# A two-layer graph network: the degree row is loaded inside the gather, and the degree scaling is spread over other work

**Trace summary.** How to read it: one execution, slowest core, us unless ns; L and a number is a source line. 1 busy time by engine, 2 the same in 40 slices (tenths; PEclk the granted TensorE clock), 3 DMA queues, 4 the chain that set the end, 5 groups by cost and what they waited for, 6 DMA issues and landing times. The chain is left out here.

```text
span 3607.2 us, 57675 instructions
## 1 busy us (share of the span) xinstructions
PE 2799.1 (78%) x19480; PEld 2039.3 (57%) x19480; DVE 2187.2 (61%) x5549; ACT 1121.7 (31%) x2254; POOL 1568.5 (43%) x1595
## 2 busy tenths in 40 slices
PE   3732788886997888838469993289999977997998
PEld 2630555553584555527468992177777765765554
DVE  6926766553353334346768655688888744886544
ACT  1302233331340111103213332244444413334554
POOL 1020777772006777712014335577777752341000
PEclk9755899998998999968679996589999997997999
DMA  5214445543025555444423336744444342111000
GB/s 155 98 43 144 127 157 165 176 159 95 0 72 186 164 165 165 148 152 140 157 79 92 95 94 205 253 126 132 123 130 130 114 147 88 49 41 37 21 26 25
DMA packets 233273, 421.95 MB, mean 117 GB/s; under 512 B 32391, under 2 KB 173885, under 8 KB 227279
## 3 DMA queue, kind: packets, MB, share of 16 engines
q0 software_dynamic: 68544, 186.80, 18.0%
q1 hardware_dynamic: 149302, 169.92, 14.1%
q10 hardware_dynamic: 15196, 62.19, 4.6%
HBM read 314.87 MB, written 103.92 MB: 116 GB/s over the span
## 5 line engine op out<-in xcount | busy, mean ns | idle before, releaser
L1217 POOL DMA_INDIRECT scr<-xn_table,src_i x476 | 453.3, 952 | 183.8 <-issue 157.6
L1217 POOL DMA_INDIRECT scr<-h_table,src_i x364 | 347.9, 956 | 316.8 <-issue 313.1
L1217 POOL DMA_INDIRECT xnT<-xn_table,src_i x364 | 361.8, 994 | 233.0 <-issue 225.8
L1058 PE MATMUL psum<-scr 128*128 128x128 f32 (+1 forms) x3360 | 344.3, 257 | 57.9 <-issue 55.1
L1058 PEld LDWEIGHTS psum<-scr 128*128 128x128 f32 (+1 forms) x3360 | 322.8, 154 | 96.8 <-issue 70.6
L2883 POOL DMA_INDIRECT scr<-xn_table,scr x112 | 120.6, 1077 | 256.2 <-PE psum L2959 173.1
L1065 DVE SCALAR_TENSOR_TENSOR agg<-psum,agg 128x256 f32 (+1 forms) x182 | 88.9, 489 | 232.0 <-PE psum L1052 177.0
L4083 PE MATMUL psum<-scr 128*128 128x512 f16 (+2 forms) x1197 | 209.0, 329 | 16.6 <-ACT scr L4021 9.8
L837 ACT ACTIVATE scr<-scr,agg 128x128 f16<-128x128 f16 x510 | 186.0, 397 | 90.1 <-DVE scr L820 83.0
L715 ACT ACTIVATE agg<-psum 128x392 f16<-128x392 f32 x240 | 118.9, 497 | 280.7 <-PE psum L742 279.7
L753 PE MATMUL psum<-scr,agg 128*128 128x512 f16 x735 | 198.3, 390 | 0.9 <-DVE agg L685 0.9
(11 more groups left out here) (508 smaller groups left out, 6228.8 us busy)
## 6 DMA issues: line engine op xcount, KB each, us to landing
adjacency_table<-agg ACTq DMA_DIRECT2D x15, 1568.0 KB, 6.1
scr<-adjacency_table ACTq DMA_DIRECT2D x15, 1568.0 KB, 7.5
expert_results<-scr SPq DMA_DIRECT2D x56, 256.0 KB, 3.1
scr<-xnT_table SPq DMA_DIRECT2D x98, 128.0 KB, 2.7
xnT<-xnT_table SPq DMA_DIRECT2D x2, 5376.0 KB, 22.8
agg<-in_L_ffn_W SPq DMA_DIRECT2D x16, 512.0 KB, 9.0
scr<-xn_table,src_i POOLq DMA_INDIRECT x476
x_table<-scr SPq DMA_DIRECT2D x14, 512.0 KB, 3.4
```

Of the source, the lines that this page charges most:

```text
L1058: last = pe.matmul(bank[b][:, s, :], lhs, hot_tile(hot_b, t), start=(t == 0 and n == 0), stop=(t == CT - 1 and n == pieces - 1))
L1217: g.indirect_dma_start(out=rows[:, u, t, :], out_offset=None, in_=table, in_offset=bass.IndirectOffsetOnAxis(ap=index(t), axis=0)).then_in ...
```

**Old kernel.**

- time, median of 3 runs: 3618.07 us (3616.83 to 3621.19)
- profiled execution: its time, and its span: 3609.09 us, 3607.2 us
- PE / PEld busy: 2799.1 us (78%) / 2039.3 us (57%)
- DVE, ACT, POOL busy: 2187.2 us (61%), 1121.7 us (31%), 1568.5 us (43%)
- mean granted clock of PE: 0.879 of full speed
- DMA: 421.95 MB, mean 117 GB/s

**Reference program.**

```python
def _gcn_conv(x, W, row, col, n_nodes):
    xl = x @ W.T
    deg = jax.ops.segment_sum(ones, col, num_segments=n_nodes)
    dis = jnp.where(deg > 0, deg ** (-0.5), 0.0)
    norm = dis[row] * dis[col]
    msg = xl[row] * norm[:, None]
    return jax.ops.segment_sum(msg, col, num_segments=n_nodes)

h = relu(batchnorm(_gcn_conv(x, W1, row, col, n_nodes)))
h = batchnorm(_gcn_conv(h, W2, row, col, n_nodes))
gnn = relu(h + x)
...
k, v = inst_norm(k), inst_norm(v)
dots = einsum('bhnd,bhne->bhde', k, v)
out = einsum('bhnd,bhde->bhne', q, dots) / n
mix = einsum('bnf,cf->bnc', out, Wout) + bout
x = x + gnn + mix
```

**Change tried.** The load of the `dis` row moves into the gather: ScalarE issues it in the last dense turn, into the buffer that held the adjacency tiles. The dense turns are spread over 3 chunks fewer, so that the last ones have none. The first aggregate is no longer multiplied as a whole; `first_conv` multiplies each unit of 512 or 384 nodes one step before TensorE takes it, and GpSimd clears `agg[:, 2, :]` after the last multiplication. `gather_second` and `fold_attention` become one block, in which the two halves of the second aggregate are multiplied between VectorE's steps of the fold. Semaphores are cleared and given back after `first_conv` and `gather_second`, where it was after `gather_first` and `fold_attention`.

```diff
+TAIL = 3
...
# Dense.__init__
-        self.of_chunk, spent, share = [[] for _ in range(n_chunks)], 0.0, sum(costs) / (n_chunks - 1)
+        of_chunks = n_chunks - 1 - (TAIL if keeps else 0)
+        self.of_chunk, spent, share = [[] for _ in range(n_chunks)], 0.0, sum(costs) / of_chunks
+        self.dis_loaded = c.sem(name + "_dis_loaded") if keeps else None
         for t, cost in enumerate(costs):
-            self.of_chunk[min(int(spent / share), n_chunks - 1)].append(t)
+            self.of_chunk[min(int(spent / share), of_chunks)].append(t)
...
+    def load_dis(self, a):
+        a.dma_start(self.c.agg[:, 2, :], self.c.dis_row.partition_broadcast(P)).then_inc(self.dis_loaded, 16)
...
     def scalar(self, a, t):
+        if t == self.n_turns - 1 and self.kept:
+            a.wait_ge(self.sliced, self.dt * self.SLICES)
+            for b in range(2):
+                a.wait_ge(self.kept[b], 16 * len(range(b, self.dt, 2)))
+            self.load_dis(a)
...
# StoredDense
-            self.of_chunk[t * (n_chunks - 1) // self.n_turns].append(t)
+            self.of_chunk[t * (n_chunks - 1 - TAIL) // self.n_turns].append(t)
+        self.dis_all = adjacency.rearrange("p a h n -> p (a h n)").bitcast(F32)
+        self.dis_loaded = c.sem(name + "_dis_loaded")
...
+    def load_dis(self, a):
+        a.dma_start(self.dis_all, self.c.dis_row.partition_broadcast(P)).then_inc(self.dis_loaded, 16)
...
+        if t == self.n_turns - 1:
+            a.wait_ge(self.sliced, DT)
+            self.load_dis(a)
...
# gather_first
         def _(sp):
             sp.wait_ge(kept, 16)
-            sp.dma_start(c.agg[:, 2, :], c.dis_row.partition_broadcast(P)).then_inc(dis_loaded, 16)
 
         def _(v):
             v.tensor_copy(c.m0.rearrange(flat), side.sums)
-            v.wait_ge(dis_loaded, 16)
-            for k in range(2):
-                v.tensor_tensor(c.agg[:, k, :], c.agg[:, k, :], c.agg[:, 2, :], ALU.mult)
...
# first_conv
         def _(g):
+            g.wait_ge(by_dis, 2 * NS)
             g.memset(c.agg[:, 2, :], 0.0)
...
                 for h, (t0, nt) in enumerate(HALVES):
+                    pe.wait_ge(by_dis, s * 2 + h + 1)
...
+            def scale(s, h):
+                acc = c.agg[:, 0:2, columns(s, h)]
+                v.tensor_tensor(acc, acc, c.agg[:, 2:3, columns(s, h)].broadcast_to([P, 2, HALVES[h][1] * P]), ALU.mult
+                                ).then_inc(by_dis, 1)
+
             def turn(s, last_step):
                 for h, (t0, nt) in enumerate(HALVES):
+                    if not last_step:
+                        scale(s + 1, h)
...
+            v.wait_ge(c.dis_loaded, 16)
+            for h in range(2):
+                scale(0, h)
...
# gather_second
         def _(sp):
-            sp.dma_start(dis_all, c.dis_row.partition_broadcast(P)).then_inc(done, 16)
-            sp.dma_start(c.wsum_parts, c.agg[0:3, 2, :]).then_inc(done, 16)
-            sp.wait_ge(done, c.constants.at(64))
+            sp.dma_start(woutT.rearrange("p a b -> p (a b)"), c.turned_part("L0_mix_Wout", PAIRS * D)).then_inc(folds, 16)
+            sp.dma_start(wq[:], c.inp["L0_mix_Wqkv"][0:PAIRS * P, :].rearrange("(q p) n -> p q n", p=P)).then_inc(folds, 16)
+            sp.dma_start(c.wsum_parts, c.agg[0:3, 2, :]).then_inc(stored, 16)
+            sp.wait_ge(stored, 16)
 
         def _(v):
-            v.wait_ge(done, c.constants.at(64))
-            for k in range(2):
-                v.tensor_tensor(c.agg[:, k, :], c.agg[:, k, :], dis_all, ALU.mult)
+            v.tensor_tensor(dots[:], ..., ALU.add).then_inc(added, 1)
+            v.wait_ge(added, 1)
+            v.scalar_tensor_tensor(dots[:], ...).then_inc(vec, 1)
+            v.wait_ge(dense.dis_loaded, 16)
+            v.tensor_tensor(c.agg[:, 0, :], c.agg[:, 0, :], dense.dis_all, ALU.mult)
+            v.wait_ge(pe_done, 1)
+            v.tensor_copy(t_sb[:], ...).then_inc(vec, 1)
+            v.tensor_tensor(c.agg[:, 1, :], c.agg[:, 1, :], dense.dis_all, ALU.mult)
+            v.wait_ge(pe_done, 2)
+            v.tensor_copy(c.m0[:], c.psum[:, 2, :].rearrange("p (k d) -> p k d", d=D))
...
# build
-            if phase in (gather_first, fold_attention, second_norm):
+            if phase in (first_conv, gather_second, second_norm):
                 core.give_back_sems()
```

More of the change, by code:

```diff
@@ L703, in add_halves, with alone @@
             v.tensor_tensor(c.small1[:], c.small1[:], c.psum[:, 7, D:2 * D], ALU.add).then_inc(self.halves, 1)
-    def scalar(self, a, t):
+    def load_dis(self, a):
+        a.dma_start(self.c.agg[:, 2, :], self.c.dis_row.partition_broadcast(P)).then_inc(self.dis_loaded, 16)
+    def alone(self, a):
+        if self.kept:
+            self.load_dis(a)
+    def scalar(self, a, t):
+        if t == self.n_turns - 1 and self.kept:
[3 more added lines that the diff above has]
+            self.load_dis(a)
         if t >= self.nb:
@@ L721, in scalar @@
                         ).then_inc(self.kept[tile % 2], 16)
[L723 to L726, removed]
     def tensor(self, pe, t):
@@ L919, in scalar @@
             self.load(a, tile + 1)
-    def scalar_last(self, a):
-        pass
+        if t == self.n_turns - 1:
+            a.wait_ge(self.sliced, DT)
+            self.load_dis(a)
     def vector(self, v, t):
@@ L1242, in _ @@
                         side.scalar(a, *step)
-                if dense:
-                    dense.scalar_last(a)
             with a.Else():
                 side_alone(a, side.scalar)
+                if dense:
+                    dense.alone(a)
         @block.sync
@@ L1853, in gather_first @@
     c.constants.end(16)
-    dis_loaded = c.sem("conv1_dis_loaded")
+    c.dis_loaded = dense.dis_loaded
     with c.nc.Block() as block:
@@ L1935, in first_conv @@
     loaded, ready, kept = c.constants.sem, c.sem("conv1_h1_ready"), c.sem("conv1_h1_kept")
+    by_dis = c.sem("conv1_unit_by_degrees")
     def columns(s, h):
@@ L2156, in gather_second @@
     rest = rows.rearrange("p a b c -> p (a b c)")[:, 0:2 * (ET - FIRST)].bitcast(F32)
-    dis_all = c.scr[:, SCR - NP:]
     done, split = c.constants.sem, c.sem("weights_split")
@@ L2186, in gather_second @@
     aggregate(c, c.h_tab, hot, rows, slots=(0, 1, "weight"), parts=parts, side=side, dense=dense, start=FIRST // CT, paired=True)
+    part = Carver(c.scr, SCR)
+    woutT, wq = part.take([PAIRS, D]), part.take([PAIRS, D])
+    dots, t_sb = part.take([PAIRS, P]), part.take([PAIRS, D])
+    folds, stored = c.sem("fold0_weights_loaded"), c.sem("wsum_parts_stored")
+    vec, pe_done, added = c.sem("fold0_vec"), c.sem("fold0_products"), c.sem("fold0_sums_added")
     with nc.Block() as block:
@@ L2195, in _ @@
+            sp.wait_ge(stored, 16)
         @block.vector
         def _(v):
-            v.wait_ge(done, c.constants.at(64))
-            for k in range(2):
-                v.tensor_tensor(c.agg[:, k, :], c.agg[:, k, :], dis_all, ALU.mult)
-    c.constants.end(64)
+            v.tensor_tensor(dots[:], c.psum[:, 4, :].rearrange("p (q d) -> p q d", d=P),
+                            c.m0.rearrange("p a b -> p (a b)").rearrange("p (q d) -> p q d", d=P), ALU.add).then_inc(added, 1)
+            v.wait_ge(added, 1)
@@ new lines, in _ @@
+            v.scalar_tensor_tensor(dots[:], dots[:], 1.0 / N,
+                                   c.bd64[:].unsqueeze(1).broadcast_to([P, PAIRS, P]), ALU.mult, ALU.mult
+                                   ).then_inc(vec, 1)
+            v.wait_ge(dense.dis_loaded, 16)
+            v.tensor_tensor(c.agg[:, 0, :], c.agg[:, 0, :], dense.dis_all, ALU.mult)
+            v.wait_ge(pe_done, 1)
+            v.tensor_copy(t_sb[:], c.psum[:, 0:2, :].rearrange("p a b -> p (a b)").rearrange("p (q d) -> p q d", d=D)
+                          ).then_inc(vec, 1)
@@ new lines, in _ @@
+            v.tensor_tensor(c.agg[:, 1, :], c.agg[:, 1, :], dense.dis_all, ALU.mult)
+            v.wait_ge(pe_done, 2)
+            v.tensor_copy(c.m0[:], c.psum[:, 2, :].rearrange("p (k d) -> p k d", d=D))
+        @block.tensor
+        def _(pe):
+            pe.wait_ge(vec, 1)
+            pe.wait_ge(folds, 32)
+            for q in range(PAIRS):
+                last = pe.matmul(c.psum[:, q // 2, (q % 2) * D:(q % 2 + 1) * D], dots[:, q, :], woutT[:, q, :],
+                                 start=True, stop=True)
+            last.then_inc(pe_done, 1)
+            pe.wait_ge(vec, 2)
+            for k in range(2):
+                for q in range(PAIRS):
+                    last = pe.matmul(c.psum[:, 2, k * D:(k + 1) * D], wq[:, q, k * P:(k + 1) * P], t_sb[:, q, :],
+                                     start=(q == 0), stop=(q == PAIRS - 1))
+            last.then_inc(pe_done, 1)
@@ L2203, in first_layer_sum @@
+    c.constants.end(32)
 def first_layer_sum(c):
@@ L4153 @@
 PHASES = (make_constants, prepare_edges, count_degrees, list_edges, scale_by_degrees, gather_first, first_conv,
```

(2 more changed lines are left out.)

**After the run.** New time over old: 0.9883, so faster.

The changed kernel takes 3574.24 us (median of 3 runs, 3571.2 to 3575.46) against 3618.07 us: ratio 0.9883, 95% interval 0.9866 to 0.9899, or 43.8 us less. Measured again later it took 3564.23 us against 3610.51 us, ratio 0.9868 (0.9854 to 0.9882), 46.3 us less. Both medians lie in the predicted range.

What follows compares the result with a forecast made beforehand. Taken as bound by non-overlapped waiting at the ends of the two gather stages: -24.0 + 0.9 - 2 - 24.7 - 3 + 2 = -50.8 us, giving 3567 us, range 3557 to 3578.

Steps and rivals of the forecast that it cites:

- First end: Behind the first gather: only the weight load stays exposed; the convolution's first product at 860.2 instead of 884.2, -24.0 us.
- Second end: Behind the second gather: multiplication halves lie under the fold's weight load and products; statistics at 1575.2 instead of 1599.9, -24.7 us.
- Clearing the semaphores behind the convolution: After the first convolution: the semaphore clearing that moves there costs +0.9 us.
- a quicker start of TensorE: At the convolution's start: TensorE starts slowly after idling 30.4 us; a shorter gap should save about 2 us.
- The failed term: In the gathers: dense work per chunk grows 3.4% and fits; emptying the last chunks of dense work costs little.
- the gathers' tail: At the gathers' end: emptying the last chunks of dense work takes off about 3 us.
- both loads: In the gathers: the two early loads, 3.2 MB each, delay gathers by about 2 us together.
- the step "has room": In the gathers: TensorE, busy 91%, takes the denser turns and loads; otherwise both stretch 7% (+63 us); chance of slower 0.01.

Runs made afterwards that it cites:

- first half of the change alone: The change in the first gather and first convolution only; second gather, multiplication and fold as in the kernel before: 3597.99 us against 3613.05 us, ratio 0.9959.
- second half alone: The change in the second gather and fold only; first gather and convolution as in the kernel before: 3591.84 us against 3613.05 us, ratio 0.9943.

**Why the prediction was right.**

The main cause of the gain: behind each of the two gathers stood a stretch in which a load, a multiplication of the whole aggregate and the next loads followed each other while TensorE waited, and the change took 24.2 us out of the first (30.4 to 6.2 us between the last matmul of the gather and the first product of the convolution) and 24.7 us out of the second (43.6 to 18.9 us between the last matmul and the statistics). With the first half of the change alone the kernel took 15.1 us less than before (ratio 0.9959), with the second half alone 21.2 us less (0.9943), with both 43.8 and 46.3 us less (0.9883 and 0.9868). In the profiles of the halves each gap is as short as in the whole change (6.6 and 18.8 us). By whole times the halves add to 36.3 us and leave 7 to 10 us over; since the unchanged part behind the statistics alone differed by 8 us between two executions of one program, that rest is within what the executions vary. By the spans of the profiled executions the halves add to 43.3 us, against 37.8 and 30.8 us in the two profiles of the whole change.

Point by point:

- First end: 24.0 us forecast, 24.2 us measured. The reading was that TensorE waits for the degree row, then the multiplication, then the convolution's weights, and that only the weight load of 5 us must stay. With the early loads kept and both multiplications put back whole, the gap was 19.2 us, so the load was worth 11.2 us and the multiplication 13.0 us of it.
- Second end: 24.7 us forecast, 24.7 us measured. The reading was that the multiplication's two halves fit beside the fold's weight load and products. With the multiplication whole and ahead of the fold it was 27.1 us: hiding it is worth 8.2 us, not 13.3, because ahead of the fold it already covered the weight load of 5 us.
- Clearing the semaphores behind the convolution, +0.9 us forecast: VectorE's wait at that boundary was 3.46 us instead of 2.45, so 1.0 us; the stretch from the batch norm to the second gather grew by 1.9 us in all. The 2 us for a quicker start of TensorE behind the shorter gap: the convolution's first part took 1.4 us less.
- The failed term is the first gather: the prediction took 3 us off the gathers' tail and added 2 us for both loads, and put the denser turns (3.4% more dense work per chunk) at nothing, since TensorE, busy 91% in a stretch, had room. The first gather grew by 9.4 us instead: its tail gave 6.3 us, but issuing its gathers took 15.7 us more. The second gather bore out the term: 465.5 us before, 465.1 us in the change, and GpSimd's wait for TensorE there fell from 3.7 to 1.2 us. Against the forecast of 1 us less for both, the first gather accounts for 10.4 of the 13.0 us between the forecast 50.8 us and the 37.8 us by which the profiled spans differ.

What lengthened the first gather? Not the denser turns alone: put alone into the kernel before they gave a gather of 493.2 us (495.7 before) and an unchanged time (ratio 1.0001, 0.9992 to 1.0010). In issuing they did cost 5.9 us, which the shorter tail gave back. Nor can the early load do it, for it is issued 15 us before the gather's end, when all but three of the gathers are out; it can only touch the tail, which with the denser turns was 11.4 to 12.7 us with the load and 10.3 us without it. What the traces show beside the denser turns is the clock. TensorE ran at one of two levels, 2.4 GHz or 1.2 GHz (granted clock 1.0 or 0.5). The five executions with the denser turns, in order of their time at the lower level:

| time at 1.2 GHz in the first gather, us | TensorE busy, us | GpSimd's wait for TensorE, us | the gather, us |
|---|---|---|---|
| 67.6 | 423.9 | 15.1 | 493.2 |
| 74.4 | 427.5 | 21.0 | 497.8 |
| 75.7 | 428.1 | 20.7 | 499.0 |
| 85.2 | 433.4 | 28.6 | 505.0 |
| 85.3 | 433.5 | 28.6 | 505.1 |

The last four are of what is one program up to that point; the last two are the changed kernel. In the three executions with the turns spread as before the lower level took 57.5, 63.7 and 60.4 us, GpSimd waited 7.2, 4.1 and 7.6 us for TensorE, and the gather took 495.7, 495.0 and 495.1 us: there its length didn't move with the clock.

So the step "has room" was wrong in that it took the idle part of TensorE for slack. With the denser turns TensorE had become what the gathers wait for, and time lost at the lower level went into the stage. How much of the 9.4 us is the denser turns' and how much the clock's is not separated: no execution with the denser turns had as little time at the lower level as those without, so the denser turns may bring a part of that time themselves. With the turns spread over all but the last chunk and the row still loaded early, the first gather took 495.1 us, but the whole kernel was no faster (3568.87 against 3564.23 us, intervals overlapping), since the second load then landed too late for the second gather (469.7 us instead of 465.1).

What the engine did before the clock fell can be seen: ahead of each fall inside this gather TensorE had waited for a tile that VectorE makes for a dense turn, 0.7 to 9.3 us at a time. The longest such wait of the changed kernel:

```profile
453.07 0.51 PE L754 MATMUL psum<-scr,xnT 128*128 128x98 f16 x4 [9.28 <-DVE scr L678]
```

and the granted clock was 1.00 from 436 to 446 us and 0.50 from 447.4 to 460.9 us. Why one execution has more such time than another stays open: two executions of the very same kernel agreed to 0.1 us in this stage, two kernels that differ from it only behind the gather took 6 and 7 us less. The Trainium skill (TensorE: Matmul & The Clock Gate, "What's actually happening") says that "the default state is throttled, and activity releases the throttle". The trace agrees: from 857 to 884 us of the kernel before, where TensorE did nothing, the granted clock was 0.50. The sentence doesn't tell why kernels with the same work differ here.

**What to carry to other kernels.**

Where a stage ends in a load, then a pass over all of the data, then the next stage's load, look for the pass's operands in buffers that become free before the end, and apply the pass unit by unit just ahead of its consumer: here two such passes of 13.3 us and two row loads of 10 us and more were hidden, the first down to the weight load of 5 us and a barrier, the second down to the 18.9 us of the fold. Leave an early bulk load enough of the stage behind it to land and for the gathers that it holds up to catch up. And a busy share is no measure of slack when the clock can drop: TensorE was busy 85% of the first gather (91% in one stretch), and work per chunk only 3.4% denser already made the gathers wait for it.

**What the runs showed of the hardware.**

A bulk load of 3.2 MB issued from ScalarE's queue beside running gathers holds the gathers' rows back for nearly its whole length: TensorE stood still for 11.4 us in the changed kernel, and its next matmul came at 1522.22 us, 12.6 us after the load's issue; with the load 9.5 us later it came 12.5 us after it. GpSimd went on issuing every 1.25 us. In the DMA view of the changed kernel from 1512 to 1520 us, inside the load (queue: packets, MB, share of 16 engines):

```profile
q10 hardware_dynamic: 109, 2.73, 91.2%
q0 software_dynamic: 112, 0.33, 14.0%
```

The gathers (q0) aren't shut out, but slowed: 0.33 MB in 8 us, or 0.04 MB per us. Ahead of the load, from 1490 to 1505 us, they moved 1.57 MB in 15 us, or 0.10 MB per us:

```profile
q0 software_dynamic: 569, 1.57, 36.5%
```

Inside the load the two queues had nearly the same number of packets, 109 and 112, but a packet of the load had about 25 KB and one of the gathers about 3 KB. With the load 9.5 us later the numbers were 103 and 100 packets over 8 us. The Trainium skill (DMA: Bandwidth & Descriptors, "Queues, rings and completion order") has each engine take turns between the queues that have work, packet by packet. The trace agrees with its equal counts of packets. What the sharing costs a gather is the measured number above. The load itself took 11.7 to 12.7 us from issue to landing beside the gathers over all runs, and 10.6 us without them.
